# A graph attention layer: x's second load and the result in transfers of eight partitions on eight DMA engines, in place of one over sixteen

**Profile.** The page is one execution under the profiler, slowest core; times in us unless marked ns, Lnnn a source line. Parts: engine busy times, 40 slices in busy tenths (PEclk is TensorE's granted clock), DMA queues, the critical chain, the costliest instruction groups (busy, mean ns, idle before and its releaser), DMA issues.

```text
span 691.0 us, 23354 instructions
## 1 busy us (share of the span) xinstructions
PE 607.5 (88%) x10437; PEld 602.8 (87%) x10437; DVE 555.6 (80%) x900; ACT 576.5 (83%) x585; POOL 327.7 (47%) x363
## 2 busy tenths in 40 slices
PE   0107999999999999999999999999989998999893
PEld 0007999999999999999999999999989898898893
DVE  6696999888886988888887888788867776777776
ACT  5107899999996999799997999799969987799850
POOL 3988995349832935375226533464227423411000
PEclk9999999999999999999999999999999999999997
DMA  9999999999999999999999999999999999999930
GB/s 176 105 116 107 107 107 107 107 107 107 107 108 107 115 121 107 128 107 107 126 110 107 107 107 128 107 107 108 128 107 107 107 109 126 107 107 107 128 32 17
DMA packets 73270, 75.00 MB, mean 109 GB/s; under 512 B 4432, under 2 KB 70096, under 8 KB 73168
## 3 DMA queue, kind: packets, MB, share of 16 engines
q0 software_dynamic: 69632, 67.13, 103.3%
q1 hardware_dynamic: 3536, 6.36, 2.8%
HBM read 272.70 MB, written 2.10 MB: 398 GB/s over the span
## 4 chain that ended last, share of the span: by engine, by line
PE 82%; DVE 6%; ACT 4%; issue 3%; POOL 2%; DMA 2%; SPq 0%; DVEq 0%; ACTq 0%
PE acc L707 64%; PE turned L694 16%; ACT work L647 3%; DMA h<-in_x 2%; PE acc L758 1%; POOL last L531 1%; DVE s_raw L807 1%; DVE work L886 1%; DVE seen L890 1%; POOL edges L451 0%; DVE quo L816 0%; DVE last L946 0%; DVE neg_t L822 0%; ACT val L622 0%; DVE quo L817 0%
## 5 line engine op out<-in xcount | busy, mean ns | idle before, releaser
L647 ACT ACTIVATE work<-s_row,t 128x1024 int8<-128x1024 f32 x512 | 540.1, 1163 | 15.4 <-DVE work L886 11.6
L707 PE MATMUL acc<-val,work 128*128 128x130 f16 x8192 | 518.0, 220 | 0.0
L707 PEld LDWEIGHTS acc<-val,work 128*128 128x128 fp8e5 x8192 | 484.9, 97 | 0.0
L451 POOL DMA_DIRECT2D edges<-in_adj x256 | 184.3, 723 | 247.0 <-PE turned L694 193.1
L885 DVE TENSOR_TENSOR work<-turned,work 128x512 int32<-128x512 int32 x256 | 176.5, 689 | 109.4 <-PE turned L694 109.1
L694 PE MATMUL turned<-ident_b,edges 128*128 128x128 bf16 x2048 | 162.9, 220 | 42.6 <-DMA edges<-in_adj 19.9
L890 DVE TENSOR_TENSOR seen<-turned,seen 128x512 int32<-128x512 int32 x256 | 175.0, 684 | 0.0
L886 DVE SCALAR_TENSOR_TENSOR work<-work,turned 128x512 int32<-128x512 int32 x256 | 173.3, 677 | 0.0
L694 PEld LDWEIGHTS turned<-ident_b,edges 128*128 128x128 bf16 x2048 | 132.2, 114 | 46.1 <-issue 23.7
L667 ACT ACTIVATE last<-acc 128x390 f32<-128x390 f32 (+1 forms) x42 | 15.5, 477 | 22.1 <-PE acc L707 22.1
L463 POOL TENSOR_TENSOR last<-last,coef 128x2080 f32<-128x2080 f32 x7 | 25.8, 3687 | 4.5 <-ACT last L667 4.3
(11 more groups left out here) (103 smaller groups left out, 187.1 us busy)
## 6 DMA issues: line engine op xcount, KB each, us to landing
edges<-in_adj POOLq DMA_DIRECT2D x256, 256.0 KB, 42.4
h<-in_x SPq DMA_DIRECT2D x4, 512.0 KB, 6.4
last<-in_x SPq DMA_DIRECT2D x8, 256.0 KB, 8.5
out<-last SPq DMA_DIRECT2D x8, 256.0 KB, 6.1
a_b<-in_L_gnn_a SPq DMA_DIRECT2D x1, 64.0 KB, 12.7
```

The lines of the kernel that those rows point to most:

```text
L451: pool.dma_start(edges[:, v, g], adj_rows[:, b, g * PAIR:(g + 1) * PAIR, v * SCOLS:(v + 1) * SCOLS]).then_inc(slot_in[v], 16)
L647: ins = act.activation(side[:, :, c], s_row[:, b * ROWS:(b + 1) * ROWS], ACT.Sign, bias=t[:, chunk:chunk + 1], scale=1.0)
L707: ins = pe.matmul(acc[:, bank, o:o + 2 * W], mask[:, k * P:(k + 1) * P, c], (val1, val2)[m][:, u * PAIR + c, :], start=u == 0 and c == 0 a ...
```

**Old kernel.**

- median of 3 runs: 693.1 us (692.93 to 693.63)
- the profiled execution: 692.76 us, span 691.0 us
- TensorE matmul busy: 607.5 us (88%)
- ScalarE busy: 576.5 us (83%)
- VectorE busy: 555.6 us (80%)
- GpSimd busy: 327.7 us (47%)
- granted TensorE clock: 0.992

**Task.**

```python
# x (8192, 64) f32, adj (8192, 8192) int32 of 0 and 1, a (128, 1) f32
h = jnp.maximum(_layernorm(x, axis=-1), 0.0)
wh1, wh2 = h @ a[:64], h @ a[64:]
e = wh1 + wh2.T
e = jnp.where(e > 0, e, 0.2 * e)
attention = jax.nn.softmax(jnp.where(adj > 0, e, -9e15), axis=1)
out = x + jax.nn.relu(attention @ h)
```

**Change tried.** Each transfer of 128 partitions of 2 KB (256 KB) becomes sixteen of eight partitions (16 KB), issued one behind the other by SyncE. This holds for the eight loads of `x_block` and the eight stores of y. Each of the sixteen adds 16 to the semaphore, so the waits count 256 for a block in place of 16. The order of the stages and the first load of x are unchanged.

```diff
+OCTET = 8
+FULL = 16 * (P // OCTET)
...
+            def x_in_parts(b):
+                for i in range(0, P, OCTET):
+                    sp.dma_start(blocks(x_block[i:i + OCTET]), x_cols[i:i + OCTET, b:b + 1]).then_inc(x_block_in, 16)
...
             sp.wait_ge(ext_ready, 2)
-            sp.dma_start(blocks(x_block), x_cols[:, 0:1]).then_inc(x_block_in, 16)
+            x_in_parts(0)
             for b in range(NB):
                 sp.wait_ge(y_done, b + 1)
-                sp.dma_start(out_rows[:, b:b + 1], blocks(y)).then_inc(y_out, 16)
+                for i in range(0, P, OCTET):
+                    sp.dma_start(out_rows[i:i + OCTET, b:b + 1], blocks(y[i:i + OCTET])).then_inc(y_out, 16)
                 if b < NB - 1:
-                    sp.dma_start(blocks(x_block), x_cols[:, b + 1:b + 2]).then_inc(x_block_in, 16)
-            sp.wait_ge(y_out, 16 * NB)
+                    x_in_parts(b + 1)
+            sp.wait_ge(y_out, FULL * NB)
...
             def finish(b):
                 v.wait_ge(att_done, b + 1)
-                v.wait_ge(x_block_in, 16 * (b + 1))
+                v.wait_ge(x_block_in, FULL * (b + 1))
                 if b:
-                    v.wait_ge(y_out, 16 * b)
+                    v.wait_ge(y_out, FULL * b)
...
-            v.wait_ge(x_block_in, 16 * NB)
-            v.wait_ge(y_out, 16 * (NB - 1))
+            v.wait_ge(x_block_in, FULL * NB)
+            v.wait_ge(y_out, FULL * (NB - 1))
```

**Predicted.** The prediction took the adjacency stream to bound the kernel through the slowest DMA engine. It added 10.5 us for bytes, 1 for small packets and 3.5 for the tail, 15 in all: 708 us, range 697 to 720.

**Outcome.** Run time went up by 2.4%.

The changed kernel takes 710.06 us (median; 709.07 to 710.82) against 693.11 us: ratio 1.0236, 95% interval 1.0223 to 1.0249, or 17.0 us slower. The profiled execution took 710.82 us with a span of 709.0 us (before: 692.76 and 691.0).

What follows compares the result with a forecast made beforehand.

Steps and rivals of the forecast that it cites:

- The bound: At the adjacency stream: it bounds the kernel, and time added on the slowest DMA engine moves the end one for one.
- The same eight each time: In x loads and y stores: the same eight engines carry every transfer; if they change, only the tail is left, 697 us.
- the engines' term: On eight DMA engines before the last edges land: 10.5 us for extra bytes, plus 1 us for small packets.
- small packets: On a loaded engine: 225 more packets under 512 B, allowed 1 us in all.
- two prices: For the extra bytes on eight engines: 12 us by the queue's packet time, 9.5 us by the stream's pace; 10.5 taken.
- The tail: At the last store: sixteen issues in place of one, exposed at the end, add 3.5 us.
- the price of an issue: On SyncE: some 0.19 us fixed per issue, by a line through 128 and 256 rows; sixteen take 3 to 5.4 us.

**Why the prediction was right, and what it left out.**

**The main cause.** x's second loads and the stores of y went in transfers of eight partitions, and these load the same eight DMA engines each time. The engines were saturated by the adjacency stream (DMA share 1.12 in the long windows), and each of the eight got 246 KB more ahead of the last edges; that let the last edges land 11.3 us later (677.8 in place of 666.5 us). With the last store left whole, transfers of eight partitions took 706.37 us, and transfers of sixteen partitions, on sixteen engines, 693.38 us, ratio 0.9996 (0.9986 to 1.0006) to the kernel before. The rest of the 17.0 us is the last store's sixteen serial issues and TensorE's lower clock behind the late edges.

**The bound.** The prediction said that the stream of adjacency loads sets the end and that time added on the slowest DMA engine moves it one for one. It held: TensorE's last wait for edges ended at 677.87 in place of 666.57 us, 11.3 us late like the last landing.

**The same eight each time.** This was assumed, with a time of 697 us should it fail. After the change the DMA share is 0.58 and 0.57 from 655 to 665 us, half of its 1.12, while the last loads of the stream are still landing: half of the engines are done. The first landing of the last slot came 9.3 us earlier than before, and the last 11.3 us later. With transfers of four partitions the share stood at 0.28, a quarter, and the landings of the last slot fell in two heaps, 48 up to 655.1 us and 16 from 678.9 us on. The Trainium skill ("DMA: Bandwidth & Descriptors", section "Why a DMA increments its semaphore by 16 and not by 1") says that such a transfer runs on the lowest-numbered k engines; the traces agree in the number, 8 and 4, and in that they stay the same ones, and do not show their numbers.

**The size of the engines' term.** Forecast were 10.5 us for the bytes and 1 us for small packets; 11.3 us were measured, in one execution, and 11.9 in another with the same stream of loads. Sixteen transfers a block that lay on all sixteen engines, with as many packets on each as a loaded engine of the changed kernel has, took 695.62 us, 2.1 us over before, and the last landing was 2.4 us late. So the number of transfers and packets is the small part and the bytes the large one. Small packets alone can't be priced by these runs: 105 more on each engine, in transfers of sixteen partitions, moved the last landing by 0.4 us, less than the 0.6 us between two executions.

The 10.5 us were a middle of two prices, 12 us by the packet time of SyncE's queue and 9.5 by the pace of the adjacency stream. The runs bear out the second. A block's 33.5 MB in 82 us are 25.6 KB a us on each of sixteen engines. At that pace the 131 KB that the loads alone put on each of the eight engines are 5.1 us, and their last landing came 5.2 us late; the stores' 115 KB are 4.5, and it came 4.5 late (closer than the 0.6 us of scatter). For both together the pace gives 9.6 us. At the end of the seventh block, where both had put 213 KB on an engine (8.3 us), the delay was 8.8 us; the last block added 2.5 more for the two transfers left, which are 1.3 us by the pace (2.6 in the other execution). Why it did so is open, and so the middle of the two prices came nearer to the measured total than the better price by chance. With parts of four, three times the extra bytes on four engines, the pace gives 28.8 us and 25.3 were measured; each of the last three blocks added 3.2 to 4.1 us, near the 3.8 of its bytes, so the missing part was lost earlier. A slowest engine of before that lies outside the four, and hides their first extra work, would fit that; it is argued, not shown.

**The tail.** Forecast were 3.5 us for the last store's sixteen issues; 4.0 us were measured, and with that store alone put back the kernel took 706.37 in place of 710.06 us. The sum came out close, but by two errors that cancel. The sixteen issues took 6.38 us in place of 0.34, so 6.0 more and not 3.5, beyond even the 3 to 5.4 that were given for them. And from the end of the last issue to the end of the span it was 709.0 - 706.63 = 2.4 us, where it had been 691.0 - 686.61 = 4.4: 2.0 us came back there, which the prediction had left out. The failed step is the price of an issue. The prediction took a line through issues of 128 and 256 rows and read 0.19 us off it for a small one; the median issue of a store of eight partitions is 0.296 us (of a load 0.295), and the next one follows 0.04 us later, which makes 5.38 us for sixteen, as most stores before the last one took. The last store's took 1.0 us more.

**What was left out.** TensorE's clock. In the changed kernel its last wait for edges is 3.69 us long (0.46 before), and the granted clock in the window 675 to 680 us, in which the wait ends, is 0.68, a mean of a stretch at 2.4 GHz and one at 1.2. Two units of 256 columns that take 4.75 us at full clock took 7.44: 2.7 us that no term of the sum held. In the kernel before, the granted clock is 1.00 in this window. The loss isn't the same each time: with the last store put back the wait was 3.84 us and the two units took 6.35 us (1.6 more), and with parts of four 3.76 us and 6.00 (1.3 more). With this, 11.3 + 2.7 + 4.0 = 18.0 us, the difference of the two spans; the medians differ by 17.0, so 1.0 us of this account is scatter between executions.

**What to carry to other kernels.**

When the DMA engines are saturated, a transfer's price is what it adds to the fullest engine, not its bytes over sixteen; traffic of 3.9 MB beside a stream of 268 MB (eight blocks of 33.5 MB), laid on half of the engines, delayed the stream by 11 us here, and cutting the same transfers at sixteen partitions in place of eight, with the last store whole, cost nothing that could be measured. The pace of the stream on one engine priced the extra bytes of either direction alone within the scatter, and those of both together 1.7 us too low. Such a skew shows in no mean of the long windows (1.12 before and after); look at the end of the stream, where the DMA share stays at a half or a quarter for 10 us and more, and at the spread between the first and the last landing of one slot. Of a transfer that ends the kernel, ask first how many serial issues it has, and after a late last load, what the clock does to the work behind the wait.

**What the runs showed of the hardware that was not expected.**

- The price of an issue on SyncE's queue didn't lie on a line in its rows. With the gap to the next one, and in the shortest stretches of the timeline, a transfer of eight partitions took 0.34 us (5.37 us for 16), one of four the same (10.79 us for 32), one of sixteen partitions 0.45 (3.57 us for 8) and one of sixteen partitions by half rows 0.46 to 0.49 (7.29 and 7.78 us for 16). A single transfer of all 128 partitions took 0.34 us without a gap, less than one of sixteen partitions among others. So neither the rows nor the number of engines orders them alone, and what does is not shown.
- The engines are not level before the change either: the DMA share falls to 0.79 and 0.55 ahead of the last landing, and the 64 landings of the last slot spread over 19.1 us, those of the same slot of the first block over 9.0. After the change the spread of the last slot is 39.7 us, with parts of four 54.1.
